# Banks, wider sums of squares and identity products between two layers of a fused kernel

## The edit

In the last three steps of layer zero the second half of each out projection goes to bank 0, and from the second half of step 61 on TensorE waits for the accumulation before last instead of the last one. The matmuls that sum the squares have 32 equal columns instead of one; the readers take every 32nd column. TensorE multiplies by an identity, with results that nothing reads: 10 matmuls of 512 columns in bf16 before the last step's out projections, and in the prologue of layer one 7 after the transposes and 4 after the first values.

```diff
+WIDE = 32
...
+        def at_end(t):
+            return isinstance(t, int) and t >= STEPS - 3
+        def out_bank(t, u):
+            return bank[0 if u and at_end(t) else 5]
...
+                out = out_bank(t, u)
                 m = GT * (s // 2) + 2 * u
                 part = acc[:, m:m + 2, :].rearrange("p t n -> p (t n)")
-                dve.tensor_tensor(part, bank[5][:], part, ALU.add).then_inc(acc_done, 1)
+                dve.tensor_tensor(part, out[:], part, ALU.add).then_inc(acc_done, 1)
...
-                dve.tensor_scalar(ms_first[:], bank[1][:, 0:BT], 1.0 / (HEADS0 * D0), 1e-5, ALU.mult, ALU.add)\
+                dve.tensor_scalar(ms_first[:], bank[1][:, 0:BT * WIDE:WIDE], 1.0 / (HEADS0 * D0), 1e-5, ALU.mult, ALU.add)\
...
-                    pe.matmul(bank[1][:, m:m + 1], ssq[:, m * P:(m + 1) * P], ones[:], start=True, stop=True)\
+                    pe.matmul(bank[1][:, m * WIDE:(m + 1) * WIDE], ssq[:, m * P:(m + 1) * P],
+                              ones[:].to_broadcast([P, WIDE]), start=True, stop=True)\
                         .then_inc(squares_summed, 1)
...
+            def fill(n):
+                for _ in range(n):
+                    pe.matmul(bank[2][:], identb[:], wb[:].rearrange("p c n -> p (c n)"), start=True, stop=True)
...
             def back(t, s, pair, u):
...
-                wait(pe, acc_done, 2 * t + u)
+                wait(pe, acc_done, 2 * t + u - (at_end(t) and 2 * t + u > 2 * STEPS - 6))
+                if at_end(t) and 2 * t + u == 2 * STEPS - 5:
+                    pe.wait_ge(g_act, STEPS)
+                out = out_bank(t, u)
...
-                        last = pe.matmul(bank[5][:, m * HID:(m + 1) * HID], a[:, s % 2, toks], b[i][:],
+                        last = pe.matmul(out[:, m * HID:(m + 1) * HID], a[:, s % 2, toks], b[i][:],
...
             for u in range(2):
                 back(STEPS - 2, BODY - 2, PAIRS - 2, u)
+            fill(10)
             for u in range(2):
                 back(STEPS - 1, BODY - 1, PAIRS - 1, u)
             sum_squares(TILES - GT, TILES)
...
-            dve.tensor_scalar(ms[:], bank[1][:, 0:TILES], 1.0 / (HEADS0 * D0), 1e-5, ALU.mult, ALU.add)\
+            dve.tensor_scalar(ms[:], bank[1][:, 0:TILES * WIDE:WIDE], 1.0 / (HEADS0 * D0), 1e-5, ALU.mult, ALU.add)\
...
+        def fill(n):
+            for _ in range(n):
+                pe.matmul(bank[5][:].rearrange("p (i n) -> p i n", i=4), identb[:],
+                          identb[:].rearrange("p (o n) -> p o n", o=1).to_broadcast([P, 4, P]), start=True, stop=True)
...
         def prologue():
             turn_x(0)
-
+            fill(7)
             pe.wait_ge(ms_done, 1)
             pe.wait_ge(wqkv_split, 1)
             project_qk(0, 0)
 
             pe.wait_ge(wv_split, 1)
             project_v(0, 0)
+            fill(4)
             project_qk(0, 1)
             project_v(0, 1)
             scores(0, 0)
```

## The computation

```python
x = L0_attn_hidden_states
xn = _layernorm(x)
s = _L0_attn_ref(xn, ...)              # ends in: gate * rmsnorm(attn) @ out_w.T
g = _silu(_L0_ffn_ref(xn, ...))        # int8 linear
x = x + s * g
xn = _layernorm(x)
s = _L1_attn_ref(xn, ...)              # causal softmax attention
g = _silu(_L1_ffn_ref(xn, ...))        # experts
x = x + s * g
```

## Baseline

| | before |
|---|---|
| median of 3 runs | 1128.46 us (1128.27 to 1131.05) |
| profiled execution, its own time | 1130.84 us |
| its span | 1129.1 us |
| TensorE (PE) busy | 1067.5 us, 95% |
| VectorE (DVE), ScalarE (ACT), GpSimd (POOL) busy | 731.0, 590.1, 315.3 us |
| mean granted clock of TensorE over the span | 0.98 |
| granted clock 670 to 676 us, 676 to 680, 680 to 708 | 1.00, 0.78, 0.50 |
| granted clock 708 to 712, 712 to 716, 716 to 720, 720 to 730, 730 to 740 | 0.88, 0.57, 0.90, 0.53, 1.00 |
| first load of expert weights in layer one | begins 699.03 us, takes 4.55 us |

### Its profile

How to read it: one execution, slowest core, us unless ns; L and a number is a source line. 1 busy time by engine, 2 the same in 40 slices (tenths; PEclk the granted TensorE clock), 3 DMA queues, 4 the chain that set the end, 5 groups by cost and what they waited for, 6 DMA issues and landing times. The chain is left out here.

```text
span 1129.1 us, 24753 instructions
## 1 busy us (share of the span) xinstructions
PE 1067.5 (95%) x8352; PEld 907.0 (80%) x8352; DVE 731.0 (65%) x2397; ACT 590.1 (52%) x1427; POOL 315.3 (28%) x321
## 2 busy tenths in 40 slices
PE   5999999999999999999999997889999999999996
PEld 4888888888888888888888886778878787878875
DVE  6866656656656656566566564676766767676763
ACT  7545545445545455455455442465555646565553
POOL 7324324314323333234243323421111111011000
PEclk9999999999999999999999995799999999999999
DMA  5001001001001001001000002100000000000000
GB/s 207 2 1 46 4 1 47 0 0 46 0 0 46 0 0 46 0 0 46 0 0 1 1 1 75 71 1 11 2 9 0 9 0 9 0 9 9 0 10 10
DMA packets 10445, 20.46 MB, mean 18 GB/s; under 512 B 1312, under 2 KB 7328, under 8 KB 10400
## 3 DMA queue, kind: packets, MB, share of 16 engines
q1 hardware_dynamic: 10400, 19.88, 5.0%
HBM read 17.78 MB, written 2.10 MB: 18 GB/s over the span
## 5 line engine op out<-in xcount | busy, mean ns | idle before, releaser
L446 POOL TENSOR_TENSOR gated_lo<-gated,gated_hi 128x512 fp32r<-128x512 f32 x64 | 82.9, 1295 | 361.2 <-ACT gated_hi L550 361.2
L824 PE MATMUL bank<-xn_hi,w_hi 128*128 128x512 f32 x380 | 155.9, 410 | 0.9 <-ACT q L505 0.9
L824 PE MATMUL bank<-xn_lo,w_hi 128*128 128x512 f32 x380 | 149.2, 393 | 0.0
L824 PE MATMUL bank<-xn_hi,w_lo 128*128 128x512 f32 x380 | 148.3, 390 | 0.0
L631 DVE SCALAR_TENSOR_TENSOR gated<-th,bank 128x512 f32<-128x512 f32 x64 | 44.0, 687 | 131.4 <-ACT sq L555 127.0
L1596 ACT ACTIVATE prob<-prob,nmax 128x256 f32<-128x256 f32 x128 | 64.7, 506 | 117.1 <-DVE nmax L1401 116.3
L640 DVE TENSOR_TENSOR acc<-bank,acc 128x512 f32<-128x512 f32 x128 | 88.3, 690 | 47.2 <-PE bank L950 47.2
L611 DVE TENSOR_TENSOR aw<-bank,decay 128x256 f32<-128x256 f32 x256 | 106.5, 416 | 0.0
L913 PE MATMUL bank<-aw,v 128*64 128x256 f32 (+1 forms) x1024 | 98.6, 335 | 0.0
L1687 PE MATMUL bank<-w_hi,xh 128*128 128x384 f32 x192 | 76.2, 397 | 19.5 <-DVE hT_lo L1441 18.8
L618 DVE TENSOR_TENSOR q_lo<-q,q_hi 128x512 fp32r<-128x512 f32 x64 | 52.2, 816 | 64.9 <-ACT q_hi L509 64.8
(11 more groups left out here) (224 smaller groups left out, 3054.2 us busy)
## 6 DMA issues: line engine op xcount, KB each, us to landing
w_stage<-in_w SPq DMA_DIRECT2D x16, 640.5 KB, 4.8
w<-in_w SPq DMA_DIRECT2D x3, 768.0 KB, 6.0
x<-in_x SPq DMA_DIRECT2D x4, 512.0 KB, 6.2
out<-xo SPq DMA_DIRECT2D x8, 256.0 KB, 2.1
w<-in_w SPq DMA_DIRECT2D x1, 1152.0 KB, 9.9
wqkv<-in_wqkv SPq DMA_DIRECT2D x1, 776.0 KB, 9.6
w_out<-in_wo SPq DMA_DIRECT2D x1, 256.0 KB, 9.7
w_sc<-in_ffn_sc SPq DMA_DIRECT2D x1, 128.0 KB, 8.2
```

Of the source, the lines that this page charges most:

```text
L446: pool.tensor_tensor(gated_lo[:, s % 2, :], gated[:], gated_hi[:, s % 2, :].bitcast(F32), ALU.subtract).then_inc(gated_split, 1)
L824: last = pe.matmul(out, a[:, i, c, cols], b[:, c, toks], start=(c == 0 and a is w_hi and b is xn_hi), stop=(c == CH - 1 and a is w_lo))
```

## On the chip

New time over old: 0.9929, so faster.

The kernel with the change took 1121.02 us, median of 4 runs (1120.34 to 1121.81), against 1128.51 us before (1128.27 to 1131.05, the fourth run timed beside the change): 7.5 us less, ratio 0.9929 with a 95% interval of 0.9912 to 0.9946. The forecast was 1120.6 us. The ratios with their intervals are estimates over the runs and differ a little from the quotients of the medians.

A forecast was written before the change was run, and what follows sets the result against it. TensorE alone was taken to bound layer zero's drain, then VectorE. Saving 6.5 to 8.3 us there, all on the path, plus 0.3 us in layer one, gave 1120.6 us, range 1117.0 to 1123.6 us.

The forecast's parts named there:

- The main cause: Layer zero's drain: second bank removes 1.80 us; ten tiles need about 2.4 us, attention product done 5 us earlier.
- Clock or wait: Layer zero's drain: TensorE's 1.80 us wait goes, and the clock, which fell to 0.50 right behind it, may stay up.
- VectorE as the next limit: Layer zero's drain: VectorE, busy until 683.44 us, limits next; GpSimd's split starts about 684.8 instead of 688.37 us.
- Behind the split: Layer zero's end: without alternation, two halves and four tiles take 2.4 us at full clock, 4.2 us at half.
- Identity products: Layer zero, before the last projections: ten identity products fill TensorE's gap until GpSimd's split; no separate gain given.
- Layer one: Second projection, 2.6 us at half clock, may save 1.2 us or lose 1.3 us; 0.3 us gain counted.
- The other side: Clock falls anyway: layer zero ends only 1.7 us earlier, layer one gives back 1.3 us; 1128.1 us (same: 0.09).

## Looking back

### Why the prediction came out right

**The main cause.** The second bank. It lets TensorE start the second half of step 61 without waiting 1.80 us for VectorE's accumulation, and without that idle time the clock stays at 1.00 through ten tiles of squares and the last attention product. These take 2.31 and 1.52 us instead of 4.26 and 2.83 us, and no more than that in each of the six profiles of kernels with the second bank. Forecast were 2.4 us for the tiles and the product done at about 681 us; it was done at 680.6 us. (The forecast's 0.22 us a tile is not the half of 0.50 us that it was read from, which is 0.25 us; ten tiles show 0.23 us.) With the bank alone the stretch from the first half of step 61 to layer one took 15.7 us instead of 21.9 us (13.8 us with all of the change), and the median was 1123.8 us against 1128.4 us; with everything but the bank the stretch took 20.2 us, and the kernel gained nothing (ratio 1.0011, 0.9994 to 1.0027).

**Clock or wait.** The prediction counted the 1.80 us as gone and had the clock fall "right behind" them. With the wait kept and filled by eight products that nobody reads, tiles and product ran at the high clock (2.29 and 1.52 us) and the stretch took 17.0 us: 4.9 of the 8.1 us come back by the clock. The length of the wait by itself cost nothing in front of the last split: that began 9.57 us behind the start of the stretch with the wait filled, 9.59 us with the bank, and 13.14 us before. What the bank adds to the clock lies behind the split, where TensorE no longer waits 0.88 us for accumulations: 1.3 us with the bank alone, and 1.8 us more in the profile of all of the change, in which the clock stayed up to the end of layer zero.

**VectorE as the next limit.** Forecast: VectorE busy until 683.4 us, split at 684.8 us, 6.5 to 8.3 us saved at the end of layer zero. Measured in the profile: the gating at 683.45 us with no idle time before it, the split at 684.88 us, 8.1 us saved. This step held.

**Behind the split.** Forecast: without alternation the last step's two halves of the out projection and the last four tiles of squares take 2.4 us at the high clock, 4.2 us at the low one. Measured: 2.5 us in the profile after, 4.4 us with the bank alone. This step held too, and the range from it was needed: in five of the six profiles with the second bank the clock fell in the wait for the split or behind it.

**Identity products.** Forecast: they fill the gap in front of the last projections. They fill it in part only (2.1 us of about 4 us), and do not hold the clock surely: of three profiles with the same program up to there, the last four tiles took 0.97 us in one and 1.75 us in two. With a second effect taken out of layer one (below), the median of all of the change was 1.4 us below that of the bank alone, with runs that overlap, and the stretch took 14.9 and 14.8 us, so that the trace does not show where the 1.4 us lie. Without identity products and with 32 columns the kernel took 1124.6 us, and with the ten products put back 1119.9 us in only 4 runs; how much of these 4.7 us is theirs stays open, since the traces give them no more than 1.4 us of that stretch and the effect below moves both kernels.

**Layer one.** Forecast: 0.3 us gained there, by the clock of one projection. This was the weak term: from that projection's start to the scores behind it the profile shows 3.7 instead of 3.8 us. The eleven identity products of the prologue bring nothing that shows (1119.9 us without them, 1121.0 us with them, timed apart), but layer one's beginning is not constant: it took 55.0 us before, 52.7 us after, and 48.8 to 56.0 us in other profiles. Two things move it. The first is the clock: behind the operation named below it was low from about 719 to 729 us before, and from 712 to 716 us after, and from that operation's end to the second sequence's transposes the profiles took 34.3 and 31.7 us. That is where the 2.3 us between them lie, as the operation itself cost both the same. Why the clock came back sooner is not shown. The second is a meeting that the prediction did not see: VectorE's operation on 18 columns takes 3.3 us when GpSimd's split of expert weights started just before it, and 0.18 us when the split is made to wait. With the split held back the beginning took 49.3 us both without and with the change, so in that pair of profiles the change gives layer one nothing.

**The size.** 8.1 us of the stretch are one pair of profiles. In another profile of the kernel before (with only that split held back) the clock returned by itself for the last projections (0.97 from 688 to 692 us) and the stretch took 19.4 us; with the split held back on both sides the medians differ by 5.3 us. The 7.5 us measured lie between that and the 10.3 us between the spans of the first pair. The forecast was summed from a profile of before that lay 2.3 us above its median and in which the low clock lasted until about 709 us; in the two other profiles with the wait unfilled it was back between 688 and 692 us. So the mechanism was forecast, but that the number came out within 0.4 us is in part luck.

**The other side.** All ten tiles, product and identity products at half speed, 1128.1 us: it did not come, as tiles and product kept the high clock in every profile with the bank. Where they did not, in the kernel with everything but the bank (3.13 and 2.83 us), the time was 1129.6 us.

The Trainium skill, page "SBUF — State Buffer", section "Who interferes with whom", says that VectorE, in a mode that uses two ports, contends with GpSimd for a shared pair, and that whichever issues first has the pair for its whole instruction while the other blocks. The times agree: the operation on 18 columns began at 706.84 us, behind the start of a split that ran from 706.63 to 710.08 us, and ended at 710.12 us. Which mode it ran in no run here shows. The Trainium skill, page "TensorE: Matmul & The Clock Gate", Part 1, says that the number of matmuls at the low clock at a kernel's start differs from run to run of the same kernel. The traces compared here bear on the middle of a kernel: there the same four tiles took 0.97 and 1.75 us with the same program up to them, a difference of the same kind.

### What to carry to other kernels

A short wait of TensorE at the end of a dense phase can cost far more than its length (here 1.80 us, whose length was hidden behind VectorE, cost 4.9 us by the clock): look at the duration of the matmuls behind it, and if they are twice as long, remove the wait (another bank) before anything else. Products that nobody reads can stand in where the wait can't go, but only where TensorE would be idle, and not as a sure hold. Before a gain of half a per cent is put down to a change, see whether another part of the kernel scatters by as much; here a GpSimd pass beside small VectorE operations did.

### What the runs showed of the hardware

- In nine of the ten profiles the clock fell before the end of layer zero, during an idle stretch of TensorE of 0.88 to 4.04 us or within about 2 us behind it; in the profile after, 1.80 us of idle time behind the identity products left it at 1.00. The same idle time does not always give the same clock.
- How long the low clock lasted differs as well: with the same program up to there it was low from 678 to about 709 us in one profile (before) and from 678 to 688 us in another (before with the third split held back).
- An fp32 sum over partitions of 128 columns costs 0.23 us a tile with 1 or 32 output columns (2.29 and 2.31 us for ten), so up to 32 columns the width is free.
- An operation of 18 columns on VectorE was recorded as 3.3 us busy while it waited for GpSimd; of 4 columns (a conversion) 2.95 us in the profile with the bank alone.
